# Projection jobs counted in three parts, copied out of their banks by the part they end in, and norm statistics in two steps

**Profile.** One profiled execution on the slowest core, in us unless ns is written; L12 is line 12 of the kernel. 1 busy time (PEld: TensorE's weight loads), 2 busy tenths in 40 slices (PEclk: granted clock), 3 DMA queues, 4 the chain that ended last, 5 costly groups with the idle time before them and its releaser, 6 DMA issues.

```text
span 2518.7 us, 77573 instructions
## 1 busy us (share of the span) xinstructions
PE 2227.9 (88%) x19968; PEld 1419.3 (56%) x19968; DVE 1856.1 (74%) x10314; ACT 2062.4 (82%) x7816; POOL 1516.8 (60%) x2439
## 2 busy tenths in 40 slices
PE   3699999899989899998999998999998999999977
PEld 1455555565555555555555555555555555555545
DVE  4577777777777777777777777787777787777756
ACT  3688888788888888888888888888888898888867
POOL 3366556576556676565675565675566665566645
PEclk9899999999999999999999999999999999999989
DMA  7476565576564676564675665675655765655631
GB/s 173 99 138 131 103 130 114 117 140 122 111 129 106 121 143 110 116 121 116 125 135 110 121 122 115 128 135 109 120 119 113 137 131 106 125 116 119 120 76 50
DMA packets 461104, 300.48 MB, mean 119 GB/s; under 512 B 228433, under 2 KB 460881, under 8 KB 460881
## 3 DMA queue, kind: packets, MB, share of 16 engines
q1 hardware_dynamic: 460880, 298.45, 59.6%
HBM read 71.83 MB, written 25.17 MB: 39 GB/s over the span
## 4 chain that ended last, share of the span: by engine, by line
PE 38%; DVE 22%; issue 16%; ACT 10%; POOL 5%; DMA 4%; SPq 3%; DVEq 1%; ACTq 0%; POOLq 0%
PE job_bank L775 19%; PE pt_bank L798 6%; PE o_bank L815 4%; DVE neg L603 4%; ACT probs L507 4%; DMA h<-h_rows 4%; PE score_bank L788 3%; DVE stats L624 2%; DVE live L650 2%; DVE part_lo L664 2%; ACT probs_t L545 2%; ACT part_hi L519 1%; POOL pair_sum L450 1%; PE post_bank L849 1%; DVE row_sum L644 1%
## 5 line engine op out<-in xcount | busy, mean ns | idle before, releaser
L507 ACT ACTIVATE probs<-neg,neg_max 128x128 f32<-128x128 f32 x3072 | 1189.5, 393 | 87.2 <-DVE neg_max L603 87.2
L775 PE MATMUL job_bank<-h,w_hi 128*128 128x512 f16 x2304 | 734.0, 382 | 128.9 <-DMA h<-h_rows 59.7
L545 ACT ACTIVATE probs_t<-pt_bank 128x512 f32<-128x512 f32 x768 | 452.2, 589 | 218.8 <-PE pt_bank L798 211.7
L507 ACT ACTIVATION_READ_ACCUMULATOR probs<-neg,neg_max 128x1 f32 x3072 | 592.1, 193 | 0.0
L775 PE MATMUL job_bank<-w_hi,h 128*128 128x384 f16 x1536 | 420.5, 329 | 92.4 <-DVE part_lo L664 60.8
L798 PE MATMUL pt_bank<-ident,probs 128*128 128x128 f32 x3072 | 468.2, 275 | 17.7 <-ACT probs_t L545 17.5
L798 PEld LDWEIGHTS pt_bank<-ident,probs 128*128 128x128 f32 x3072 | 379.3, 142 | 157.0 <-ACT probs L507 31.3
L775 PE MATMUL job_bank<-h,w_lo 128*128 128x512 f16 x1152 | 439.0, 381 | 0.0
L475 POOL TENSOR_TENSOR o_lo<-o_norm,o_hi 128x384 f16<-128x384 f32 x128 | 117.2, 916 | 482.5 <-ACT o_hi L552 482.5
L775 PEld LDWEIGHTS job_bank<-h,w_hi 128*128 128x128 f16 x2304 | 202.6, 98 | 308.0 <-issue 92.0
L450 POOL TENSOR_TENSOR pair_sum<-neg 128x256 f32<-128x256 f32 x384 | 280.2, 730 | 153.3 <-DVE neg_max L603 139.6
(11 more groups left out here) (58 smaller groups left out, 3600.6 us busy)
## 6 DMA issues: line engine op xcount, KB each, us to landing
stack<-part_hi SPq DMA_DIRECT2D x768, 128.0 KB, 3.3
stack<-part_lo SPq DMA_DIRECT2D x384, 128.0 KB, 3.4
x_norm<-in_x SPq DMA_DIRECT2D x32, 768.0 KB, 6.1
x_res<-in_x SPq DMA_DIRECT2D x32, 768.0 KB, 4.8
out_x<-result SPq DMA_DIRECT2D x128, 192.0 KB, 1.9
adj<-in_adj SPq DMA_DIRECT2D x64, 256.0 KB, 3.1
h<-h_rows SPq DMA_TRANSPOSE x256, 3.6
stack<-in_L_gnn_Wq SPq DMA_DIRECT2D x2, 576.0 KB, 7.4
```

What stands on the lines that cost most here:

```text
L507: last = act.activation(probs[c % 2][:, h, :], neg[c % 2][:, h, :], ACT.Exp, bias=neg_max[:, b, first + h:first + h + 1], scale=-1.0, accu ...
L545: act.activation(probs_t[b % 2][:, first:first + HC, :].rearrange("p h q -> p (h q)"), pt_bank[:, :], ACT.Copy).then_inc(probs_t_ready, 1)
L775: last = pe.matmul(to, stationary, moving, start=(m == 0), stop=(m == MATMULS - 1))
```

**Timings so far.**

| | before |
|---|---|
| time, median of 3 | 2521.08 us (2520.01 to 2521.20) |
| profiled execution: time | 2520.48 us |
| profiled execution: span | 2518.7 us |
| granted TensorE clock, mean | 0.985 |
| PE (TensorE matmul) busy | 2227.9 us, 88% |
| PEld (weight load) busy | 1419.3 us, 56% |
| ACT (ScalarE) busy | 2062.4 us, 82% |
| DVE (VectorE) busy | 1856.1 us, 74% |
| POOL (GpSimd) busy | 1516.8 us, 60% |

**Task.**

```python
def layer0(h, adj):                                  # 12 heads, HD = 32
    q, k, v = split(h @ Wq + bq), split(h @ Wk + bk), split(h @ Wv + bv)
    scores = einsum('bhqd,bhkd->bhqk', q, k) / sqrt(HD) + beta * adj
    scores = where(adj > 0, scores, -9e15)
    return merge(softmax(scores) @ v)

def layer1(x, adj):
    q, k, v = split(x @ Wq.T), split(x @ Wk.T), split(x @ Wv.T + bv)
    a = einsum('bnhd,bmhd->bhnm', q, k) * D ** -0.5 + adj
    a = where(all(a == 0, -1), -inf, a)
    return merge(nan_to_num(softmax(a)) @ v) @ Wo.T + bo

h = relu(layernorm(x)); x = x + layer0(h, adj)
h = relu(layernorm(x)); x = x + layer1(h, adj)
```

**Change tried.** TensorE's work is the same, with the same number of matmuls in each slot; their division in three parts is now written out, and differs from before only in the last slot. All work gets a pair (slots behind, place in the slot). On ScalarE, `part_hi` of a job that ends in the first part comes right behind the exponentials of its own slot, ahead of `probs_t`; one of the second part stays at the end of its slot; one of the third comes at the start of the next slot. On VectorE, `part_lo` and `v` of a job of the first part come in the same slot, behind the biased scores and ahead of the inverse sums; those of the second part stay at the next slot's start, and those of the third come behind that slot's scores. The DMAs that stack them follow. `bn_stats` stays at the end of its slot, and `bn_aggr` with what follows it moves to the next slot, behind the scores. `inv_live` goes: `live` and `inv1` are multiplied straight into `inv_wide`. Bodies that were written in the loops stand in functions of their own with the same instructions (`take_o`, `norm_o`, `make_result`, `make_rows`, `copy_turned`, `copy_inverse`, `high_o`, `centre`, `add_rows`, `add_out_bias`).

```diff
@@ -36,11 +36,41 @@
 
 
 
-PROJ = ((3, 4, 10, 3, 5, 10, 8, 5, 11, 11, 7, 13), (8, 6, 10, 8, 4, 10, 3, 4, 13, 5, 5, 14))
+PROJ = (
+    ((1, 1, 1), (2, 2, 0), (4, 4, 2), (1, 1, 1), (2, 2, 1), (4, 4, 2), (3, 3, 2), (2, 2, 1), (4, 4, 3), (4, 4, 3),
+     (3, 3, 1), (5, 5, 3)),
+    ((3, 3, 2), (2, 2, 2), (4, 4, 2), (3, 3, 2), (2, 2, 0), (4, 4, 2), (1, 1, 1), (2, 2, 0), (5, 5, 3), (2, 2, 1),
+     (2, 2, 1), (5, 5, 4)),
+)
+
+HIGH_AT = ((0, 1), (0, 3), (1, 0))
+LOW_AT = ((0, 2), (1, 0), (1, 1))
 MATMULS = 3 * KC
 
 
 NORM_SLOTS = (0, 2, 3, 5)
+
+STATS_AT = (0, 2)
+MOMENTS_AT = (1, 1)
+CENTRE_AT = (1, 3)
+SPLIT_AT = (2, 1)
+TURN_H_AT = (4, 1)
+SCORES_AT = 2
+INVERSE_AT = (1, 2)
+WEIGH_AT = (2, 3)
+TURN_INV_AT = (2, 3)
+INV_T_AT = (3, 0)
+O_T_AT = (3, 0)
+O_NORM_AT = (3, 0)
+O_HI_AT = (3, 2)
+O_LO_AT = (3, 1)
+TURN_ROWS_AT = (4, 0)
...
 
-    def parts(self, s):
+    def part(self, s, r):
 
         if self.project is None:
-            return (), (), ()
-        first = sum(self.counts()[:s])
-        todo = [divmod(m, MATMULS) for m in range(first, first + self.counts()[s])]
-        one = (len(todo) + 2) // 3
-        if s == SLOTS - 1:
-            one = (len(todo) + 1) // 2
-        return todo[:one], todo[one:2 * one], todo[2 * one:]
-
-    def jobs_done(self, s):
-
-        if self.project is None or s < 0:
             return []
-        return [j for part in self.parts(s) for j, m in part if m == MATMULS - 1]
+        first = sum(sum(c) for c in self.counts()[:s]) + sum(self.counts()[s][:r])
+        return [divmod(m, MATMULS) for m in range(first, first + self.counts()[s][r])]
+
+    def jobs_due(self, at, s, place):
+
+        return [j for t in (s - 1, s) if 0 <= t < SLOTS for r in range(3) if at[r] == (s - t, place)
+                for j, m in self.part(t, r) if m == MATMULS - 1]
...
@@ -301,7 +325,6 @@
         pv_done = sem("pv_done")
         o_taken = sem("o_taken")
         inv1_done = sem("inv1_done")
-        inv_live_done = sem("inv_live_done")
         inv_wide_ready = sem("inv_wide_ready")
         inv_turned = sem("inv_turned")
...
-                    u, b = finished(p, s, 5)
-                    if of_layer(u, b, 1):
-                        sp.wait_ge(result_ready, u.group * GROUP + (b + 1))
-                        sp.dma_start(out[u.group * GROUP + b, :, :], result[b][:, :]).then_inc(stored[b], 16)
-                    for j in p.jobs_done(s - 1):
+                    for j in p.jobs_due(LOW_AT, s, 0):
                         if j < QK_JOBS:
                             stack(p.project, j)
-                    u, b = normed_in(p, s, 4)
-                    if u is not None:
-                        sp.wait_ge(h_rows_ready, u.n * GROUP + (b + 1))
-
-                        if b == 0 and some(u.n * JOBS - JOBS):
-                            sp.wait_ge(job_done, u.n * JOBS - JOBS)
-
-                        sp.sem_inc(h_turning, 1)
-                        sp.dma_start_transpose(
-                            h[u.parity][:, :, :, P * b:P * (b + 1)].rearrange("p l c t -> p (l c) t"),
-                            h_rows[b % 2][:, :, :].rearrange("p l d -> p (l d)")).then_inc(h_in[b % 2], 16)
+                    for place in range(2):
+                        u, b = finished(p, s, place, STORE_AT)
+                        if of_layer(u, b, 1):
+                            sp.wait_ge(result_ready, u.group * GROUP + (b + 1))
+                            sp.dma_start(out[u.group * GROUP + b, :, :], result[b][:, :]).then_inc(stored[b], 16)
...
+                    for place in (1, 2):
+                        for j in p.jobs_due(LOW_AT, s, place):
+                            if j < QK_JOBS:
+                                stack(p.project, j)
...
+                    for place in range(3):
+                        u, b = finished(p, s, place, X_MID_AT)
+                        if of_layer(u, b, 0):
+                            add_rows(u, b)
+                        u, b = finished(p, s, place, O_LO_AT)
+                        if of_layer(u, b, 1):
...
+                        u, b = normed_in(p, s, place, SPLIT_AT)
+                        if u is not None:
+                            split(u, b)
...
             def phase(p):
                 for s in range(SLOTS):
-                    u, b = finished(p, s, 3)
-                    if of_layer(u, b, 1):
...
-                        act.activation(inv_t[:, :, :].rearrange("p c q -> p (c q)"), inv_bank[:, 0:DIM],
-                                       ACT.Copy).then_inc(inv_t_ready, 1)
-                    if p.attend is not None:
-                        exponentials(p.attend, s)
-                    u, c = unit_of_chunk(p, s - 1)
-                    if u is not None:
-                        n = chunk(u, c)
-                        act.wait_ge(probs_turned, n)
...
-                        act.activation(probs_t[b % 2][:, first:first + HC, :].rearrange("p h q -> p (h q)"),
-                                       pt_bank[:, :], ACT.Copy).then_inc(probs_t_ready, 1)
-                    u, b = finished(p, s, 3)
-                    if of_layer(u, b, 1):
...
-                        act.activation(o_hi[:, :, :], o_norm[:, :, :], ACT.Copy).then_inc(o_hi_ready, 1)
-                    u, b = normed_in(p, s, 1)
-                    if u is not None:
-                        n = u.n * GROUP + b
...
-                        act.activation(centred[b % 2][:, :], source[:, b, :], ACT.Relu,
-                                       bias=shift_var[:, b % 2, 0:1]).then_inc(centred_ready, 1)
-                    for j in p.jobs_done(s):
-                        if j < QK_JOBS:
-                            high_part(p.project, j)
+                    for place in range(4):
+                        if place == 1 and p.attend is not None:
+                            exponentials(p.attend, s)
+                        u, c = unit_of_chunk(p, s - 1)
+                        if place == 2 and u is not None:
+                            copy_turned(u, c)
+                        u, b = finished(p, s, place, INV_T_AT)
+                        if of_layer(u, b, 1):
+                            copy_inverse(u, b)
+                        u, b = finished(p, s, place, O_HI_AT)
+                        if of_layer(u, b, 1):
+                            high_o(u, b)
+                        u, b = normed_in(p, s, place, CENTRE_AT)
+                        if u is not None:
+                            centre(u, b)
+                        for j in p.jobs_due(HIGH_AT, s, place):
+                            if j < QK_JOBS:
+                                high_part(p.project, j)
...
+
+            def norm_moments(u, b):
+                n = u.n * GROUP + b
                 dve.wait_ge(stats_done, n + 1)
                 carry()
...
-                dve.wait_ge(live_done, n)
-                dve.tensor_tensor(inv_live[:, :], live[:, :], inv1[:, :], ALU.mult).then_inc(inv_live_done, 1)
                 if some(n - 1):
                     dve.wait_ge(inv_turned, n - 1)
-                dve.wait_ge(inv_live_done, n)
-                dve.tensor_copy(inv_wide[:, :, :],
-                                inv_live[:, :].unsqueeze(2).to_broadcast([P, HEADS, HEAD])).then_inc(inv_wide_ready, 1)
+                dve.wait_ge(live_done, n)
+                dve.tensor_tensor(inv_wide[:, :, :], live[:, :].unsqueeze(2).to_broadcast([P, HEADS, HEAD]),
+                                  inv1[:, :].unsqueeze(2).to_broadcast([P, HEADS, HEAD]),
+                                  ALU.mult).then_inc(inv_wide_ready, 1)
...
                 bias_slot = SLOTS - 1 if p.attend is not None else 7
-                for s in range(SLOTS):
-                    u, b = finished(p, s, 3)
-                    if of_layer(u, b, 0):
...
-                        dve.tensor_copy(o_t[:, :, :].rearrange("p c q -> p (c q)"),
-                                        o_bank[:, 0:DIM]).then_inc(o_taken, 1)
-                    if of_layer(u, b, 1):
...
-                        dve.tensor_tensor(o_norm[:, :, :].rearrange("p c q -> p (c q)"), o_bank[:, 0:DIM],
-                                          inv_t[:, :, :].rearrange("p c q -> p (c q)"),
-                                          ALU.mult).then_inc(o_norm_ready, 1)
-                    for j in p.jobs_done(s - 1):
-                        if j < QK_JOBS:
-                            low_part(p.project, j)
-                        else:
-                            take_v(p.project, j - QK_JOBS)
-                    if p.bias is not None and s == bias_slot:
-                        build_bias(p.bias)
-                    u, c = unit_of_chunk(p, s + 1)
-                    if u is not None:
-                        biased_scores(u, c)
-                    u, b = finished(p, s, 5)
-                    if of_layer(u, b, 1):
...
-                        dve.scalar_tensor_tensor(result[b][:, :], post_bank[:, 0:DIM], 1.0 / W_SCALE,
```

(240 more changed lines are left out.)

26 lines of the change are left out of this document (1 added, 25 removed).

**Outcome.** New time over old: 0.9852, so faster.

| | before | after |
|---|---|---|
| time, median | 2521.08 us | 2483.34 us (2482.06 to 2485.68) |
| ratio to before, 95% interval | | 0.9852 (0.9835 to 0.9869) |
| profiled execution: time | 2520.48 us | 2483.92 us |
| profiled execution: span | 2518.7 us | 2482.1 us |
| granted TensorE clock, mean | 0.985 | 0.980 |

A forecast was written before the change was run, and what follows sets the result against it. The prediction took TensorE to bound the kernel (matmuls busy 2227.9 of 2518.7 us). Terms of 35, 20, 11 and 7 us made 73; less 15 in reserve, a gain of 58 us: 2463 us, range 2420 to 2512.

The forecast's parts named there:

- The main cause of the gain: TensorE: a job's first matmul waits until an earlier job is out of its bank, 132.5 us in all; the change shortens this.
- the worst stall: Phases where layer 1 attends: TensorE stood 2.03 us; part_hi right behind the exponentials comes about 1.1 us earlier, 35 us over 32 units.
- the v jobs: Bank waits for v: jobs taken in their own slot give back some two thirds of 30.9 us, so 20 us.
- layer 1's projection: Bank waits of layer 1's projection: half of the 22.7 us is given back, so 11 us.
- the split of the norm: Norm on VectorE in two steps: takes out no instruction of weight; no gain counted.
- The reserve of 15 us: A fifth of the 73 us sum, left for TensorE's next waits (transposes for exponentials, h through the DMA) taking up freed time.
- The inverse: Serial chain of the inverse loses one small instruction; saves perhaps 7 of the 19.0 us of waits for inv_wide.
- The way to the other side: VectorE, held by part_lo, delays inv_wide and scores 0.1 us in each of 768 slots: 77 us, making 2540 us; slower 0.09.

**Why the prediction was nearly right, with one step that failed.**

The forecast was 2463 us, 58 us of gain, in a range of 2420 to 2512 us. Measured were 2483.34 us and 37.7 us. Two effects of unlike sign stand behind that figure, and that it came within 20 us of the forecast is partly luck: with the norm left in one step the gain would have been 83 us, 25 more than forecast, and the new place of the norm's second half took 45 back. The chances were too sure. The forecast gave 0.86 to "faster" and 0.05 to "same"; if a difference under 2% counts as the same time, the 1.5% measured is "same".

**The main cause of the gain holds.** The measured gain comes from emptying the projection's PSUM banks earlier. With that alone added to the kernel before, the time was 2449.5 us, 72 us less. With that alone taken out of the changed kernel, it was 2588.1 us, 105 us more. In the traces, the waits of TensorE for `part_lo` and `v` before a job's first matmul fell from 132.5 us to 66.0 us.

**The terms for the banks.** The prediction counted 35 us for the worst stall (layer 0 projected while layer 1 attends), 20 for the v jobs and 11 for layer 1's projection, 66 in all, against 66.5 us measured as waits. That the sums agree is luck, as errors inside them cancel:
- The worst stall fell from 2.03 to 1.13 us, by 0.90 where 1.1 was expected: 29 us over 32 units, not 35.
- The v waits went wholly, 30.9 us where 20 were counted, and layer 1's went from 22.7 to 1.0 us where 11 were counted.
- Another stall of the layer 0 projection grew from 0.57 to 1.00 us per pair; nothing was counted for it. It was 0.34 us with the norm in one step.

Nor does a microsecond of wait make a microsecond of time. TensorE's idle time in the profiles fell by 17.9 us (290.8 to 272.9) and its busy time by 18.7 (2227.9 to 2209.2), for the same matmuls; together they are the 36.6 us between the two spans. Why the busy time fell was not taken apart.

**The step that failed: the split of the norm, put at nothing with the words "splitting the norm takes out no instruction of weight".** True of the instructions, and the wrong question. The prediction looked at what the split removes, not at who waits for the second half. In its new place, behind the next slot's scores and result, `shift_var` came 1.2 us later for ScalarE at the start of the phase in which layer 0 attends (it waited 1.76 us instead of 0.56). ScalarE runs in order, so all its later copies slid, and TensorE stood 2.32 us before a transpose where it had stood 0.34. Of these 1.98 us the norm's place makes 1.50; the other 0.48 is still there with the norm in one step (0.82 us), where only `part_hi` has gone ahead of `probs_t`. With the norm back in one step the kernel took 2438.3 us, 45 us less. With the norm still in two steps but the second one ahead of the scores it took 2439.8 us. So the place of the second step costs about 44 us, and the division into two costs nothing that could be seen. It is the larger part of the 60 us by which the waits for `probs_t` rose (17.5 to 77.7 us); with the norm in one step they were 36.2 us.

**The reserve of 15 us** for waits that move was too small, and a fifth of the sum came from no row. With the copies alone the waits for `probs_t` grew by 16 us (17.5 to 33.6), those for `neg_max` by 31 (24.5 to 56.0) and those for the inverse by 8 (19.0 to 27.0), some 56 us in all. The gain was still 72 us (68 between the profiled executions), because the waits for the job banks fell by 90 us (132.5 to 42.0), those for `h` by 12, and TensorE's busy time by 22. The largest of these terms, the wait for `neg_max`, was not named in the forecast; in the changed kernel it grew by 14 us (24.5 to 38.4). Most of that growth stands once per pair of units, where VectorE goes back to the start of its loop.

**Part of the 45 us is clock.** A pair interval is the time that the loop takes for one pair of units. In the changed kernel 14 of 27 last 75.8 us in the mean and 13 last 74.4. All 14 long ones have a mean granted clock of 0.98, all 13 short ones 1.00. Two in succession; columns are the stretch, its length, PE busy, granted clock, DMA share, GB/s:

```profile
1117.49:1193.02 75.53, 69.34 (x626) 0.98 0.58 122
1193.02:1267.61 74.59, 67.97 (x626) 1.00 0.57 120
```

The two windows here are of the changed kernel, each just after the same stall of 2.32 or 2.33 us, one in each of these intervals; columns as above:

```profile
1169.00:1171.00 2.00, 2.00 (x10) 0.50 0.47 148
1245.00:1247.00 2.00, 2.00 (x17) 1.00 0.49 157
```

In the first, TensorE ran at 0.50 of its clock, the 1.2 GHz level, and did 10 matmuls; in the second at 2.4 GHz it did 17. With the norm in one step only one of the 27 intervals was at 0.98, and with its second step ahead of the scores none. The long intervals are worth 14 x 1.35 = 19 us over the short ones, and the short ones still stand 13 x 0.92 + 14 x 0.92 = 25 us over the 73.5 us of the kernel with the norm in one step, whose mean clock was 0.991 against 0.980. The two make 44 us. The Trainium skill, "TensorE: Matmul & The Clock Gate", section "Part 1: The HAM clock gate", has 1.2 GHz as the state of an idle engine and 2.4 GHz as that of a busy one, and says the point of change varies because the monitor runs free of the kernel. The trace agrees as far as it goes: both levels are there, and the same stall was followed by the low level in one pair and not in the next. It does not show what decides between them.

**The inverse** was put at 7 us. The waits for it fell by 9.4 us, but with `inv_live` put back in the changed kernel the time was 2484.3 us against 2483.3, so none of it reached the end there. Two effects cancel in it. The pair intervals at full clock were 0.30 us shorter with the short inverse (74.42 against 74.72), 8 us in 27 intervals, about the 7 forecast; but 14 of the 27 then held a stretch at the lower clock, against 8, and six more of them cost 6 x 1.35 = 8 us. Why there were more is open; all four timed runs of each kernel show it in the mean clock (0.980 to 0.982 against 0.985 or 0.986). With the norm out of the way, the shorter inverse and the new division of the last slot together gave 11 us (2449.5 to 2438.3), and the intervals at full clock again differed by 0.30 us (73.78 and 73.48). That leaves little for the last slot, which was not measured alone.

**The way to the other side** was that VectorE, held by `part_lo` in its own slot, would delay inverse and scores. It needs ScalarE to be late. With `part_hi` put behind `probs_t` and `o_hi`, and the norm in one step, it is a part of what happened: the waits for the inverse grew from 16.5 to 41.2 us, those for the job banks by 48 us, and the time went from 2438.3 to 2491.1 us. With `part_hi` ahead of them the way was nearly shut: the waits for the inverse were 9.6 us in the changed kernel, less than before.

**What stays open.** The new copies are worth 72 us in the kernel before and 105 us in the changed one. The trace of the changed kernel without them (2588.1 us) shows both sets of stalls, 146.8 us for the banks and 63.4 for `probs_t`, with a mean clock of 0.974. The clock makes a part of the 33 us between the two figures: 27 of its 27 pair intervals have a mean clock of 0.98, against 14 with the new copies, while in the kernel before it was 8 against 4. At about 1.4 us each, the estimate is 18 us in the one case and 6 in the other. The other 21 us or so were not taken apart.

**What to carry to other kernels.**

When an instruction is moved to a later place on an in-order engine, look up who consumes its result and how long that consumer already waits, even if the instruction takes 0.2 us. Here a wait of 0.56 us said that there was no slack at all, and 1.2 us of lateness on one engine became 1.5 us more of stall on another, followed in half of the pairs by a stretch at half the clock. And when a change has several parts, price each for itself: the best part was worth 72 us, and the whole 38.

**What the runs showed of the hardware.**

VectorE stands idle near the first slot of the loop with no releaser that the profile shows. Of such waits 27 are 3.2 to 3.7 us long in the kernel after and 2.6 to 3.0 us in the kernel before. The lines of the kernel after and of the kernel before:

```profile
DVE carrier_v L621 <- issue: 94.8, 29, 3.7
...
DVE carrier_v L577 <- issue: 78.0, 31, 2.9
```

The wait stands once in each pair of units, where VectorE goes back to the start of its loop; the first of the 28 rounds, which it enters without going back, has none. In the kernel after it is followed by 1.2 to 1.7 us in which TensorE waits for `neg_max` (0.6 to 0.9 in the kernel before), and by about 3 us in which ScalarE does. So what other waits give back is in part lost here. What VectorE does in that time no run here shows.
